# Making a per-channel constant in the output's channel order, and regrouping the last feed-forward

### Which function is being tuned?

```
x = input                                  # (2, 2048, 256), float32
xn = layernorm(x)
p = xn @ W1 + bias1
cs = cumsum(p, axis=1); total = cs[:, -1:]
# depthwise causal filter of M = 40 taps over time, by channel
band_sum = cs - shift(cs, M)
mem = band(p, mw[1:]) + mw[0] * (total - band_sum)
attn = mem @ W2 + bias2
ffn = xn @ (ternary(weight) * alpha).T + bias
out = x + attn + ffn
```

### Which lines change?

- Copies of W1 and of the taps with bias1, with their columns in the output's channel order, are new inputs. Totals and tap sums are taken from them, so that the constant is in that order at once. The permutation matrix, its matmul and the copy of its result are gone, and VectorE writes `consty` where it wrote `const`.
- On TensorE both halves of the last feed-forward and the totals stand ahead of the first filter tile, and all 768 tiles follow without a break. ScalarE takes both feed-forward halves ahead of set 0.
- There are two more transfers, `mwout` (42 KB, ahead of `b1rep`) and `W1out` (256 KB, behind the x loads and ahead of the filter's T loads), and one less (`perm`, 64 KB, which came last).
- TensorE no longer waits for `consty` ahead of the output.

```diff
             sp.dma_start(tapsum[:, :], tapsum_in).then_inc(mw_loaded, 16)
+            sp.dma_start(mwout[:, :], mwout_in).then_inc(mw_loaded, 16)
...
                 load_x(k)
+            sp.dma_start(W1out[:, :, :], W1out_in.rearrange("(h p) c -> p h c", p=P)).then_inc(W1out_loaded, 16)
...
-            sp.dma_start(perm[:, :], perm_in).then_inc(perm_loaded, 16)
...
-            take_ffn(LATER, [0])
+            take_ffn(LATER)
             take_y(0)
-            take_ffn(LATER, [1])
             take_y(1)
             take_y(2)
             take_y(3)
-            act.wait_ge(consty_done, 1)
+            act.wait_ge(consty_done, KH)
...
-                V.tensor_scalar(const[:, h, :], total[:, h, :], sums[:, h, C_MW0:C_MW0 + 1], b1sum[:, h:h + 1],
-                                ALU.mult, ALU.add).then_inc(const_done, 1)
+                V.tensor_scalar(consty[:, h, :], total[:, h, :], sums[:, h, C_MW0:C_MW0 + 1], b1sum[:, h:h + 1],
+                                ALU.mult, ALU.add).then_inc(consty_done, 1)
             dve.wait_ge(W2h_done, 1)
             V.tensor_tensor(W2l[:, :, :], W2[:, :, :], W2h[:, :, :].bitcast(f32), ALU.subtract).then_inc(W2l_done, 1)
-            dve.wait_ge(perm_mm, 1)
-            V.tensor_copy(consty[:, :, :], pT_ps[0][:, 2 * KH * B:3 * KH * B].rearrange("p (h b) -> p h b", h=KH)
-                          ).then_inc(consty_done, 1)
...
-            pe.wait_ge(mw_loaded, 16 * 3)
+            pe.wait_ge(mw_loaded, 16 * 4)
...
-                last = mm(y_ps[0][:, KH * TAPS + h * C_Y:KH * TAPS + (h + 1) * C_Y], mw[:, h * P:(h + 1) * P],
+                last = mm(y_ps[0][:, KH * TAPS + h * C_Y:KH * TAPS + (h + 1) * C_Y], mwout[:, h * P:(h + 1) * P],
                           tapsum[:, TAPS:TAPS + C_Y], start=True, stop=True)
...
-            feed_forward(LATER, [0])
+            feed_forward(LATER)
+            pe.wait_ge(p_done[0], CHUNKS)
+            pe.wait_ge(xsum_done, 1)
+            pe.wait_ge(W1out_loaded, 16)
+            for h in range(KH):
+                for d in range(KH):
+                    last = mm(pT_ps[0][:, B * h:B * h + B], W1out[:, d, h * P:(h + 1) * P], xsum[:, d, :],
+                              start=(d == 0), stop=(d == KH - 1))
+            last.then_inc(total_mm, 1)
             pe.wait_ge(pads_done, 1)
             pe.wait_ge(T_loaded, 16 * Q * LAGS)
-            pe.wait_ge(p_done[0], CHUNKS)
-            filter_tiles(0, SET)
-            pe.wait_ge(xsum_done, 1)
-            for h in range(KH):
-                for d in range(KH):
-                    last = mm(pT_ps[0][:, B * h:B * h + B], W1[:, d, h * P:(h + 1) * P], xsum[:, d, :],
-                              start=(d == 0), stop=(d == KH - 1))
-            last.then_inc(total_mm, 1)
-            feed_forward(LATER, [1])
-            filter_tiles(SET, 2 * SET)
-            pe.wait_ge(perm_loaded, 16)
-            pe.wait_ge(const_done, KH)
-            mm(pT_ps[0][:, 2 * KH * B:3 * KH * B], perm[:, :], const[:, :, :].rearrange("p h b -> p (h b)"),
-               start=True, stop=True).then_inc(perm_mm, 1)
-            filter_tiles(2 * SET, SETS * SET)
+            filter_tiles(0, SETS * SET)
 
             pe.wait_ge(W2l_done, 1)
-            pe.wait_ge(consty_done, 1)
             output_half(0, 0)
```

More of the change, by code:

```diff
@@ L30, in fsmn_ternary_layer @@
 def fsmn_ternary_layer(nc, x_in, W1_in, b1_in, W2_in, b2_in, mw_in, w_in, alpha_in, bias_in,
-                       ident_in, tapsum_in, b1rep_in, perm_in, out):
+                       ident_in, tapsum_in, b1rep_in, W1out_in, mwout_in, out):
     f32 = mybir.dt.float32
@@ L131, in fsmn_ternary_layer @@
         b1rep = sb("b1rep", [P, G])
-        perm = sb("perm", [P, P])
+        W1out = sb("W1out", [P, KH, D])
+        mwout = sb("mwout", [TAPS + 2, D])
         consty = sb("consty", [P, KH, B])
@@ L138, in fsmn_ternary_layer @@
         b1sum = sb("b1sum", [P, KH])
-        const = sb("const", [P, KH, B])
         biasrow = sb("biasrow", [P, D])
@@ L159, in fsmn_ternary_layer @@
         w_loaded, W2_loaded, small_loaded = sem("w_loaded"), sem("W2_loaded"), sem("small_loaded")
-        zeroed, b1rep_loaded, perm_loaded = sem("zeroed"), sem("b1rep_loaded"), sem("perm_loaded")
+        zeroed, b1rep_loaded, W1out_loaded = sem("zeroed"), sem("b1rep_loaded"), sem("W1out_loaded")
         taps_mm, taps_done, wpad_done, taps_stored = sem("taps_mm"), sem("taps_done"), sem("wpad_done"), sem("taps_stored")
@@ L181, in fsmn_ternary_layer @@
         ffn_added = [sem(f"ffn_added{u}") for u in range(2)]
-        xsum_done, total_mm, const_a, const_done = sem("xsum_done"), sem("total_mm"), sem("const_a"), sem("const_done")
-        perm_mm, consty_done = sem("perm_mm"), sem("consty_done")
+        xsum_done, total_mm, const_a = sem("xsum_done"), sem("total_mm"), sem("const_a")
+        consty_done = sem("consty_done")
         biasrow_done, biases_added = sem("biasrow_done"), sem("biases_added")
@@ L884, in _laid_out @@
     b1 = np.asarray(inputs["L0_attn_bias1"]).reshape(2, 4, 32).transpose(1, 0, 2).reshape(4, 1, 64)
-    perm = np.zeros((128, 128), np.float32)
-    perm[np.arange(128), np.arange(128).reshape(2, 2, 16, 2).transpose(3, 1, 2, 0).reshape(128)] = 1
-    return laid, {"b1rep": np.broadcast_to(b1, (4, 32, 64)).reshape(128, 64), "perm": perm}
+    out_order = np.arange(256).reshape(2, 2, 2, 16, 2).transpose(0, 4, 2, 3, 1).reshape(256)
+    mwout = np.concatenate([np.asarray(inputs["L0_attn_memory_weights"]), np.asarray(inputs["L0_attn_bias1"])[None, :]])
+    return laid, {"b1rep": np.broadcast_to(b1, (4, 32, 64)).reshape(128, 64),
+                  "W1out": np.asarray(inputs["L0_attn_W1"])[:, out_order], "mwout": mwout[:, out_order]}
 def kernel(**inputs):
```

### What does the profiler show before the change?

The page is one execution under the profiler, slowest core; times in us unless marked ns, Lnnn a source line. Parts: engine busy times, 40 slices in busy tenths (PEclk is TensorE's granted clock), DMA queues, the critical chain, the costliest instruction groups (busy, mean ns, idle before and its releaser), DMA issues.

```text
span 108.8 us, 3261 instructions
## 1 busy us (share of the span) xinstructions
PE 100.7 (93%) x1304; PEld 92.0 (85%) x1304; DVE 85.8 (79%) x182; ACT 66.3 (61%) x140; POOL 61.4 (56%) x104
## 2 busy tenths in 40 slices
PE   6987999799599999999999999999999997999980
PEld 6965699496398989897979999999999996999980
DVE  0669989699689989791956226999999999998960
ACT  5176179441979797979742324333699599997000
POOL 8917634497968776769783140000166439999300
PEclk9999999999999999999999999999999999999998
DMA  3898711699489889940000000000000002566895
GB/s 66 288 291 219 205 46 30 151 371 316 55 130 180 118 129 137 135 64 0 0 0 6 0 6 6 0 6 6 0 6 6 0 0 95 194 227 230 270 339 197
DMA packets 29054, 12.31 MB, mean 113 GB/s; under 512 B 19270, under 2 KB 29040, under 8 KB 29040
## 3 DMA queue, kind: packets, MB, share of 16 engines
q1 hardware_dynamic: 29040, 12.11, 45.8%
HBM read 7.78 MB, written 4.33 MB: 111 GB/s over the span
## 4 chain that ended last, share of the span: by engine, by line
PE 49%; DVE 29%; POOL 5%; issue 5%; ACT 5%; DMA 4%; SPq 1%; POOLq 0%
DVE p L608 10%; DVE x L622 9%; PE o_ps L706 6%; PE o_ps L707 6%; PE pT_ps L682 4%; PE pT_ps L690 4%; PE pT_ps L683 4%; PE xT_ps L672 4%; DMA W<-in_L_attn_W_dram 4%; POOL T L262 3%; PE xT_ps L776 3%; PE y_ps L776 3%; ACT xn L326 2%; DVE xn L525 1%; PE xT_ps L791 1%
## 5 line engine op out<-in xcount | busy, mean ns | idle before, releaser
L303 POOL TENSOR_TENSOR lo<-p,hi 128x512 fp32r<-128x512 f32 x14 | 18.0, 1300 | 18.5 <-ACT hi L435 18.5
L297 POOL TENSOR_TENSOR x<-x,ffn 128x512 f32<-128x512 f32 x16 | 20.4, 1292 | 6.7 <-ACT ffn L358 6.7
L513 DVE STREAM_TRANSPOSE p<-pT_ps 128x512 f32<-128x512 f32 x16 | 17.1, 1111 | 4.8 <-PE pT_ps L690 4.7
L326 ACT ACTIVATE xn<-x,shift,rstd 128x256 f32<-128x256 f32 x26 | 13.7, 591 | 6.3 <-POOL shift L280 6.3
L608 DVE STREAM_TRANSPOSE p<-T 128x512 f32<-128x512 f32 x16 | 16.9, 1100 | 0.0
L706 PE MATMUL o_ps<-wT,hi 128*128 128x256 f32 x64 | 16.5, 293 | 0.0
L707 PE MATMUL o_ps<-wT,lo 128*128 128x256 f32 x64 | 15.8, 283 | 0.0
L465 DVE BATCH_NORM_STATS2 stats<-x 128x6 f32<-128x256 f32 x32 | 11.2, 405 | 3.6 <-DMA x<-n_L_attn_input_data_dram 3.6
L682 PE MATMUL pT_ps<-hi,W1h 128*128 128x512 f32 x32 | 12.8, 401 | 0.9 <-ACT hi L351 0.8
L262 POOL MEMSET T<- 128x768 f32 x16 | 11.0, 739 | 3.6 <-DVE xn L525 3.6
L358 ACT ACTIVATE ffn<-o_ps,alpha 128x512 f32<-128x512 f32 x16 | 10.4, 681 | 3.8 <-PE o_ps L707 3.8
(11 more groups left out here) (103 smaller groups left out, 210.2 us busy)
## 6 DMA issues: line engine op xcount, KB each, us to landing
out_dram<-x SPq DMA_DIRECT2D x15, 256.0 KB, 2.6
x<-n_L_attn_input_data_dram SPq DMA_DIRECT2D x7, 512.0 KB, 6.4
T<-padded_taps SPq DMA_DIRECT2D x8, 256.0 KB
x<-n_L_attn_input_data_dram SPq DMA_DIRECT2D x2, 256.0 KB, 3.0
W<-in_L_attn_W_dram SPq DMA_DIRECT2D x2, 256.0 KB, 4.5
ffn<-in_L_ffn_weight_dram SPq DMA_DIRECT2D x1, 256.0 KB, 5.0
out_dram<-x SPq DMA_DIRECT2D x2, 128.0 KB, 2.2
T<-padded_taps SPq DMA_DIRECT2D x4, 56.0 KB
```

The costliest lines, as they stand in the source:

```text
L297: nc.gpsimd.tensor_tensor(at, at, ffn[u][:, :].rearrange("p (t c) -> p t c", t=2), ALU.add).then_inc(ffn_added[u], 1)
L303: nc.gpsimd.tensor_tensor(ylo[h][k % PAIRS][:, :], yT[h][:, k * N:(k + 1) * N], yhi[h][k % PAIRS][:, :].bitcast(f32), ALU.subtract).then_i ...
L326: return nc.scalar.activation(xn[j][:, t, :], x[:, k * CH + t, :], ACT.Identity, bias=shift[j][:, t:t + 1], scale=rstd[j][:, t:t + 1])
L513: V.transpose(dst.rearrange("p r b n -> p (b n) r"), pT_ps[h][:, :].rearrange("p (n i) -> p n i", i=L)[:, :, ::-1]).then_inc(p_done[h], 1)
```

### How long did it take before?

| what | value |
|---|---|
| time, median of three runs | 111.36 us (110.6 to 111.37) |
| the profiled execution | 110.64 us |
| its span | 108.8 us |
| TensorE busy | 100.7 us (93%) |
| VectorE busy | 85.8 us (79%) |
| ScalarE busy | 66.3 us (61%) |
| GpSimd busy | 61.4 us (56%) |
| mean granted TensorE clock | 0.997 of full speed |
| chain that ended last, by engine | TensorE 49%, VectorE 29% |
| first product with the taps (line 744) starts | 13.90 us |
| last transfer activity before the stores start | in the slice that ends at 49 us |

### What was predicted before the run?

The prediction took TensorE to set the end, with VectorE's chain bounding 66 to 92 us: 0.8 us from an earlier output plus 1.0 us of idle, 1.8 of 111.36 us, gives 109.6 us, range 108.5 to 110.8.

### Faster or slower?

The kernel now needs 1.4% less time.

The changed kernel took 109.19 us, median of four runs (108.64 to 109.6), against 111.01 us (110.6 to 111.37) for the kernel before on the same chip: ratio 0.9861, with a 95% interval of 0.9821 to 0.9901. The profiled execution took 108.64 us with a span of 106.9 us, so 1.9 us of span are gone.

A forecast was written before the change was run, and what follows sets the result against it.

The forecast's parts named there:

- What bounds the stretch: From 66 to 92 us the chain of waits runs on VectorE; from 92.23 to 105.8 us TensorE is the bound itself.
- a lead of 2.3 us: In the output: of VectorE's 3.8 us earlier transposes about 2.3 us is left, as the last filter set comes little earlier.
- The idle of about 1.0 us in the output goes: TensorE's idle in the output before 92.23 us, about 1.0 us, disappears with VectorE 2.3 us ahead.
- The output starts about 0.8 us earlier: TensorE's filter loses the permutation's 0.33 us, a 0.26 us wait for ScalarE in the last set, some 0.2 us of gaps.
- The sum, 109.6 us: Whole kernel: 0.8 us from the output's earlier start plus 1.0 us of idle, 1.8 us off 111.36 us.
- The additions start near 61.5 us: VectorE's bias additions, after totals, small arithmetic and W2's low part, start near 61.5 instead of 66.2 us.
- The feared transfer: First phase: TensorE waits for the permuted taps; landing at twice b1rep's 6.6 us, it stands 4.2 us, kernel 113.8 us.

### Why was the prediction right?

The main cause of the 1.8 us is that VectorE no longer waits for the permutation's product before its bias additions: that release alone, made in the old kernel by moving eight additions ahead of the wait, took the time from 110.75 to 109.61 us and removed 1.09 us from TensorE's two last stretches, of the 1.94 us that the whole change removes. Taken back, it costs 0.9 us: with VectorE held in the changed kernel until the second filter set was done, the time rose from 109.19 to 110.06 us, and the product that needs VectorE's last release came 0.81 us later. The rest is on TensorE itself.

- **What bounds the stretch.** The forecast read the chain as VectorE's from 66 to 92 us and TensorE's from there to the end, so that an earlier VectorE would be worth only TensorE's idle time. It held: VectorE's additions came 3.9 us and its transposes 3.9 us earlier, and the kernel gained 1.8 us. After the change the chain lies on TensorE from the totals to the last product. In the output itself the forecast left VectorE a lead of 2.3 us; its addition that TensorE had waited for came 2.07 us earlier (89.46 us instead of 91.53), which was enough by 0.31 us.
- **The idle of about 1.0 us in the output goes.** It went in both kernels in which VectorE was early and the old order was kept: the output took 22.67 us with the additions alone moved, and 22.67 us with the constant alone made in the output's order, against 23.63 us before. With TensorE's order alone changed it took 23.72 us, with the 0.64 us wait still in it. In the whole change it took 22.88 us, so that only 0.75 us of the 1.0 came: there is no wait, but the products followed one another about 0.118 us apart instead of 0.117 through the whole stretch; why is open.
- **The output starts about 0.8 us earlier.** It started 1.05 us earlier, and the stretch ahead of it was 1.19 us shorter, though the first phase ended 0.14 us later. The term was undersized, in one part: the permutation's product is 0.33 us and the wait for ScalarE ahead of the last set 0.25 us, both as forecast, but the closed gaps come to some 0.6 us, not 0.2. Three things make them up. A set that follows another kind of product takes 2.78 us in the chain and one that follows a set takes 2.62 us, and two of three such restarts are gone (0.32 us). The totals take 0.79 instead of 0.98 us behind the feed-forward. The feed-forward in one piece takes 1.92 us, and its two halves took 2.03 us.
- **The sum, 109.6 us, against 109.19 us measured.** Two terms were off in opposite directions: 0.25 us too small on the start of the output by the clock and 0.25 us too large on the output itself. That the sum came out so close (1.8 us forecast, 1.82 us measured between the medians) is in part luck. Most of the 0.4 us in the time itself is the starting point: the forecast counted from 111.36 us, the median of three runs, while the kernel before took 111.01 us beside the changed one.
- **The additions start near 61.5 us.** They started at 62.35 us. Two tiny operations on VectorE took 1.47 us instead of 0.48 us (below). It cost next to nothing: the fourth set's copy, which the transposes need, was there at 71.87 us, and they started at 71.99 us.
- **The feared transfer.** The forecast's way to a slower kernel was that TensorE would wait for the new transfer of the permuted taps. It didn't: its products with them started at 14.51 us with no wait before them.

How the two parts share the gain: the constant in the output's order alone, with TensorE's old order, brought 1.68 us in TensorE's two stretches, since without the product in the way VectorE is released early whatever the order. The order alone, with the permutation's product kept, brought 0.37 us. In device time the constant alone (0.9900 of before) and the whole change (0.9861) lie within each other's intervals, so what the order adds to it isn't settled.

### What carries over to other kernels?

A product of a third of a microsecond can cost three times itself if a long stretch on another engine waits for it: ask what is queued behind the wait, and whether it needs the result at all. Here the additions didn't, and moving half of them ahead of the wait gave more than half of the gain with a few lines. When an engine is freed early, its gain ends where the next bound begins: the 3.9 us of lead were worth about 1.2 us, the time that TensorE, the bounding engine, had waited (some 0.96 us in the output and 0.25 us ahead of the last filter set).

### What did the runs show of the hardware?

VectorE's and GpSimd's additions hold each other up. With the constant alone, one GpSimd addition that takes 1.27 us by itself took 9.67 us, and ended 1.13 us after VectorE's row of 15 additions beside it; with eight additions moved ahead it took 5.46 us beside those. The other way round, one of VectorE's operations on 128x2 elements took 1.28 us while GpSimd added, and 0.28 us otherwise. The timeline of the changed kernel:

```profile
59.13 2.50 POOL L298 TENSOR_TENSOR x<-x,ffn 128x512 f32<-128x512 f32 x2 [2.18 <-ACT ffn L359]
...
60.37 1.28 DVE L597 TENSOR_SCALAR consty<-total,sums,b1sum 128x2 f32<-128x2 f32 x1
```

The Trainium skill ("SBUF — State Buffer", section "SBUF: two separate sides") says that the two engines share a pair of ports under an exclusive lock, which a GpSimd instruction contends for with a VectorE instruction in a 2-port mode, or with one that has two SBUF inputs where GpSimd reads SBUF too; whichever starts first holds it for its whole instruction, and the other is blocked. The additions on both engines read two tiles in SBUF, and these traces agree for them. They go further for a row of instructions: GpSimd got no turn between VectorE's additions until the row paused. Whether VectorE's 128x2 operation was in such a mode no row shows.

TensorE can also pause inside a row of like products with no semaphore to wait for: with VectorE held back, the last three sets took 2.89, 3.13 and 3.05 us from one start to the next (the last to the output's), where the changed kernel's take 2.62, 2.62 and 2.73 us. The pauses stand 128 products apart, and each ends 1.40 to 1.51 us after a 16 KB packet of instructions landed; the last set's 0.12 us with the eight additions moved ahead ends 1.46 us after one. Where the packet landed 1.64 us or more ahead no pause is seen, but neither is one worth naming at three places where it landed 1.43 to 1.50 us ahead, so late instructions are the likely cause and not a proven one.
